# Scores of two cross attentions as three products of high and low halves over 32 partitions

## The diff under test

q is no longer masked. It is kept as two halves, q_hi (rounded to the float32r type) and q_lo (the rest), and k too; k's halves exist in an even and an odd part, each multiplied by a constant column `side` that holds 1/4 (the scale) on the partitions of the even or odd heads and 0 elsewhere. Scores of one pair of heads are three products (high by low, low by high, high by high) over the pair's 32 partitions with 256 columns, even and odd head side by side.

```diff
-        side = sb("side", [P, SIDES])
+        side = sb("side", [P, 2])
-        q = [[sb(f"q{i}_{h}", [P, KT, UT]) for h in range(SIDES)] for i in range(2)]
-        k_t = [sb(f"k{i}", [P, KT, UT]) for i in range(2)]
+        q = [(sb(f"q_hi{i}", [P, KT, UT], F32R), sb(f"q_lo{i}", [P, KT, UT], F32R)) for i in range(2)]
+        k_all = sb("k_all", [P, KT, UT])
+        k_t = [(sb(f"k_hi{i}", [P, KT * UB, 2, SEQ], F32R), sb(f"k_lo{i}", [P, KT * UB, 2, SEQ], F32R))
+               for i in range(2)]
...
@@ TensorE, scores of a slot
                         if c % US == 0:
-                            pe.wait_ge(s["k_taken"], t + 1)
-                        if c % US < ROWS:
-                            pe.wait_ge(s["q_even"], ROWS * t + r + 1)
-                            pe.wait_ge(s["q_odd"], ROWS * t + r + 1)
+                            pe.wait_ge(s["q_low"], t + 1)
+                            pe.wait_ge(s["k_high"], 2 * t + 2)
+                            pe.wait_ge(s["k_low"], 2 * t + 2)
+                        pair = slice(2 * r * HD, 2 * (r + 1) * HD)
                         for m in range(KT):
-                            for o in range(2):
-                                j = 2 * m + o
-                                last = nc.tensor.matmul(ps_s[c % 2][:, j * SEQ:(j + 1) * SEQ],
-                                                        q[i][2 * r + o][:, m, cols], k_t[i][:, m, cols],
-                                                        start=True, stop=True)
+                            keys = [a[pair, m * UB + c // ROWS % UB, :, :].rearrange("p o t -> p (o t)") for a in k_t[i]]
+                            last = product(nc, ps_s[c % 2][:, m * 2 * SEQ:(m + 1) * 2 * SEQ],
+                                           [a[pair, m, cols] for a in q[i]], keys, True, True)
...
@@ ScalarE
-                def even_heads(t, i, pairs):
-                    ac.wait_ge(s["q_scaled"], t + 1)
-                    for r in pairs:
-                        nc.scalar.activation(q[i][2 * r][:], q_all[:], ACT.Copy,
-                                             scale=side[:, 2 * r:2 * r + 1]).then_inc(s["q_even"], 1)
+                        last = nc.scalar.activation(q[i][0][:, m, :], ps_f[1][:, m * UT:(m + 1) * UT], ACT.Identity,
+                                                    bias=b_q[:, m:m + 1])
+                    last.then_inc(s["q_high"], 1)
+
+                def keys_high(t, i):
+                    ac.wait_ge(s["k_taken"], t + 1)
+                    for o in range(2):
+                        nc.scalar.activation(k_t[i][0][:, :, o, :], k_all[:].rearrange("p k (b t) -> p (k b) t", t=SEQ),
+                                             ACT.Copy, scale=side[:, o:o + 1]).then_inc(s["k_high"], 1)
...
-                    for half in range(2):
-                        if ahead(c, 6 + half):
-                            even_heads(t + 1, (c // US + 1) % 2, (2 * half, 2 * half + 1))
+                    if ahead(c, 6):
+                        keys_high(t + 1, (c // US + 1) % 2)
...
@@ VectorE
-                def odd_heads(t, i, pairs):
-                    dve.wait_ge(s["q_scaled"], t + 1)
-                    for r in pairs:
-                        nc.vector.tensor_scalar(q[i][2 * r + 1][:], q_all[:], side[:, 2 * r + 1:2 * r + 2], None,
-                                                ALU.mult).then_inc(s["q_odd"], 1)
+                def query_low(t, i):
+                    dve.wait_ge(s["q_high"], t + 1)
+                    for m in range(KT):
+                        last = nc.vector.scalar_tensor_tensor(
+                            out=q[i][1][:, m, :], in0=ps_f[1][:, m * UT:(m + 1) * UT], scalar=b_q[:, m:m + 1],
+                            in1=q[i][0][:, m, :].bitcast(F32), op0=ALU.add, op1=ALU.subtract)
+                    last.then_inc(s["q_low"], 1)
+
+                def keys_low(t, i, o):
+                    dve.wait_ge(s["k_high"], 2 * t + o + 1)
+                    nc.vector.scalar_tensor_tensor(
+                        out=k_t[i][1][:, :, o, :], in0=k_all[:].rearrange("p k (b t) -> p (k b) t", t=SEQ),
+                        scalar=side[:, o:o + 1], in1=k_t[i][0][:, :, o, :].bitcast(F32), op0=ALU.mult,
+                        op1=ALU.subtract).then_inc(s["k_low"], 1)
...
-                    for half in range(2):
-                        if ahead(c, 6 + half):
-                            odd_heads(t + 1, (c // US + 1) % 2, (2 * half, 2 * half + 1))
+                    if ahead(c, 5):
+                        query_low(t + 1, (c // US + 1) % 2)
+                    for o in range(2):
+                        if ahead(c, 6 + o):
+                            keys_low(t + 1, (c // US + 1) % 2, o)
...
-    at = {"side": np.kron(np.eye(P // 16), np.ones((16, 1))).astype(np.float32)}
+    at = {"side": np.kron(np.tile(np.eye(2), (4, 1)), np.full((16, 1), 16 ** -0.5)).astype(np.float32)}
```

More of the change, by code:

```diff
@@ L794, in cross_attention @@
         b_v, b_o = sb("b_v", [P, DM]), sb("b_o", [P, DM])
-        side = sb("side", [P, SIDES])
-        b_scaled = sb("b_scaled", [P, KT])
+        side = sb("side", [P, 2])
         context = sb("context", [P, UB, DM])
@@ L806, in cross_attention @@
         cnt = (sb("cnt_hi", [P, KT, UT], F32R), sb("cnt_lo", [P, KT, UT], F32R))
-        q_all = sb("q_all", [P, KT, UT])
-        q = [[sb(f"q{i}_{h}", [P, KT, UT]) for h in range(SIDES)] for i in range(2)]
-        k_t = [sb(f"k{i}", [P, KT, UT]) for i in range(2)]
+        q = [(sb(f"q_hi{i}", [P, KT, UT], F32R), sb(f"q_lo{i}", [P, KT, UT], F32R)) for i in range(2)]
+        k_all = sb("k_all", [P, KT, UT])
+        k_t = [(sb(f"k_hi{i}", [P, KT * UB, 2, SEQ], F32R), sb(f"k_lo{i}", [P, KT * UB, 2, SEQ], F32R))
+               for i in range(2)]
         v = sb("v", [P, 2, UB, HEADS, VW])
@@ L821, in cross_attention @@
         ps_o, ps_p = ps("o"), ps("p")
-        names = ("w_loaded w_high w_low side_set variance_ready scale_ready cn_loaded cn_turned cn_high "
-                 "cn_low k_ready k_taken v_ready v_taken xn_ready bias_added xn_turned xn_high xn_low q_ready q_scaled "
-                 "q_even q_odd scores_ready scores_taken scores_masked shift_ready probs_ready probs_turned "
+        names = ("w_loaded w_high w_low variance_ready scale_ready cn_loaded cn_turned cn_high "
+                 "cn_low k_ready k_taken v_ready v_taken xn_ready bias_added xn_turned xn_high xn_low q_ready q_high "
+                 "q_low k_high k_low scores_ready scores_taken scores_masked shift_ready probs_ready probs_turned "
                  "probs_copied heads_ready mixed_ready mixed_turned mixed_high mixed_low out_ready x_updated "
@@ L919, in turn @@
                         pe.wait_ge(s["v_taken"], t)
-                        pe.wait_ge(s["q_scaled"], t)
+                        pe.wait_ge(s["q_low"], t)
                     for bank, source, turned in ((ps_f[0], context, "cn_turned"), (ps_f[1], xn, "xn_turned")):
@@ L1031, in _ @@
                 nc.scalar.preload_act_table(ACT.Exp)
-                ac.wait_ge(s["side_set"], 1)
                 def turned_high(t):
@@ L1039, in turned_high, with take @@
                                              ACT.Copy).then_inc(s[high], 1)
-                def take(t, i):
+                def take(t, i, first=False):
                     if not masked:
                         ac.wait_ge(s["k_ready"], t + 1)
+                        if not first:
+                            ac.wait_ge(s["k_low"], 2 * t)
                         for m in range(KT):
-                            last = nc.scalar.activation(k_t[i][:, m, :], ps_f[0][:, m * UT:(m + 1) * UT], ACT.Identity,
+                            last = nc.scalar.activation(k_all[:, m, :], ps_f[0][:, m * UT:(m + 1) * UT], ACT.Identity,
                                                         bias=b_k[:, m:m + 1])
@@ L1049, in take @@
                     for m in range(KT):
-                        last = nc.scalar.activation(q_all[:, m, :], ps_f[1][:, m * UT:(m + 1) * UT], ACT.Identity,
-                                                    bias=b_scaled[:, m:m + 1], scale=HD ** -0.5)
-                    last.then_inc(s["q_scaled"], 1)
-                def even_heads(t, i, pairs):
-                    ac.wait_ge(s["q_scaled"], t + 1)
-                    for r in pairs:
-                        nc.scalar.activation(q[i][2 * r][:], q_all[:], ACT.Copy,
-                                             scale=side[:, 2 * r:2 * r + 1]).then_inc(s["q_even"], 1)
+                        last = nc.scalar.activation(q[i][0][:, m, :], ps_f[1][:, m * UT:(m + 1) * UT], ACT.Identity,
[6 more added lines that the diff above has]
+                                             ACT.Copy, scale=side[:, o:o + 1]).then_inc(s["k_high"], 1)
                 def front(t):
                     turned_high(t)
-                    take(t, 0)
-                    even_heads(t, 0, range(ROWS))
+                    take(t, 0, True)
+                    keys_high(t, 0)
```

(23 more changed lines are left out.)

## The computation

```python
x = x + state_space(layernorm(x))
x = x + cross_attention_0(layernorm(x), ctx, ctx)            # x0
x = x + mixture(layernorm(x))
x = x + self_attention(layernorm(x))
x = x + cross_attention_1(layernorm(x), ctx, ctx, mask, pad) # x1
x = x + routed_experts(layernorm(x))

def cross_attention(Q, K, V, ...):
    q = split_heads(Q @ Wq.T + bq)
    k = split_heads(K @ Wk.T + bk)
    v = split_heads(V @ Wv.T + bv)
    scores = einsum('bhqd,bhkd->bhqk', q, k) / sqrt(16)
    # x1 only: masked by padding and by the causal mask
    probs = softmax(scores)
    out = einsum('bhqk,bhkd->bhqd', probs, v)
    return merge_heads(out) @ Wo.T + bo
```

## The kernel as it stood

| What | Before |
| --- | --- |
| median of 3 runs | 2234.47 us (2230.86 to 2234.52) |
| profiled execution, own time | 2231.94 us |
| its span | 2230.1 us |
| TensorE matmul busy | 1722.9 us, 77% |
| TensorE weight load busy | 1580.9 us, 71% |
| VectorE busy | 1560.5 us, 70% |
| ScalarE busy | 1253.1 us, 56% |
| GpSimd busy | 805.6 us, 36% |
| TensorE busy, 700 to 860 us (in x0) | 148.86 us of 160, granted clock 1.00 |
| TensorE busy, 1580 to 1760 us (in x1) | 162.70 us of 180, granted clock 0.98 |

### Its profile

How to read it: one execution, slowest core, us unless ns; L and a number is a source line. 1 busy time by engine, 2 the same in 40 slices (tenths; PEclk the granted TensorE clock), 3 DMA queues, 4 the chain that set the end, 5 groups by cost and what they waited for, 6 DMA issues and landing times. The chain is left out here.

```text
span 2230.1 us, 34135 instructions
## 1 busy us (share of the span) xinstructions
PE 1722.9 (77%) x12269; PEld 1580.9 (71%) x12269; DVE 1560.5 (70%) x2378; ACT 1253.1 (56%) x2388; POOL 805.6 (36%) x427
## 2 busy tenths in 40 slices
PE   5465756655669997999999978996898954999980
PEld 2355545545669996889999976885888844999980
DVE  3998989989956665447767565665767654767756
ACT  4577766756535554447888633332544424888860
POOL 2988887787610000140000143442333344000005
PEclk8786868777789998999999998997999966999995
DMA  5001000001010002035666338001000016665623
GB/s 178 29 30 38 30 29 29 30 30 37 10 38 11 9 5 83 20 107 194 216 222 208 115 101 295 0 0 40 11 10 9 0 47 227 219 223 205 219 96 106
DMA packets 91799, 195.54 MB, mean 88 GB/s; under 512 B 16848, under 2 KB 66640, under 8 KB 80016
## 3 DMA queue, kind: packets, MB, share of 16 engines
q1 hardware_dynamic: 73952, 165.86, 21.7%
q0 software_dynamic: 6144, 16.79, 2.3%
q10 hardware_dynamic: 11568, 11.14, 1.5%
HBM read 150.37 MB, written 43.38 MB: 87 GB/s over the span
## 5 line engine op out<-in xcount | busy, mean ns | idle before, releaser
L87 PE MATMUL e_u<-e_xnt_lo,e_w_hi 128*128 128x256 f32 (+1 forms) x800 | 255.5, 319 | 32.9 <-DVE e_w_lo L2188 14.7
L384 PE MATMUL m_ps_t<-ident,m_h 128*128 128x128 f32 x512 | 102.5, 366 | 219.3 <-DVE m_h L686 189.2
L88 PE MATMUL e_a<-e_w_hi,e_hid_lo 128*128 128x256 f32 x928 | 262.8, 283 | 0.0
L87 PE MATMUL e_a<-e_w_lo,e_hid_hi 128*128 128x256 f32 x928 | 262.7, 283 | 0.0
L89 PE MATMUL e_a<-e_w_hi,e_hid_hi 128*128 128x256 f32 x928 | 262.6, 283 | 0.0
L384 PEld LDWEIGHTS m_ps_t<-ident,m_h 128*128 128x128 f32 x512 | 81.4, 188 | 232.8 <-DVE m_h L686 201.6
L88 PE MATMUL e_u<-e_xnt_hi,e_w_lo 128*128 128x256 f32 (+1 forms) x800 | 242.7, 303 | 0.0
L89 PE MATMUL e_u<-e_xnt_hi,e_w_hi 128*128 128x256 f32 (+1 forms) x800 | 242.2, 303 | 0.0
L671 DVE RECIPROCAL m_quot<-m_quot 128x512 f32<-128x512 f32 x64 | 212.8, 3331 | 27.6 <-POOL m_quot L266 27.3
L1738 DVE TENSOR_TENSOR e_hid_lo<-e_hid,e_hid_hi 128x256 fp32r<-128x256 f32 (+1 forms) x216 | 108.7, 504 | 172.9 <-ACT e_hid_hi L1554 170.7
L1547 ACT ACTIVATE e_hid<-e_u,e_b 128x256 f32<-128x256 f32 (+1 forms) x216 | 115.8, 536 | 138.6 <-PE e_u L89 136.6
(11 more groups left out here) (388 smaller groups left out, 4886.2 us busy)
## 6 DMA issues: line engine op xcount, KB each, us to landing
e_raw<-in_e_W SPq DMA_DIRECT2D x90, 1024.0 KB, 4.8
m_b_all<-m_rows SPq DMA_DIRECT2D x32, 512.0 KB, 3.6
regions<-zeros SPq DMA_DIRECT2D x1, 16384.0 KB, 53.3
sorted_out<-e_block_out ACTq DMA_DIRECT2D x42, 256.0 KB, 2.2
e_block_in<-regions SPq DMA_DIRECT2D x23, 256.0 KB, 3.3
e_b<-in_e_b SPq DMA_DIRECT2D x45, 128.0 KB, 5.0
sorted_in<-zeros SPq DMA_DIRECT2D x1, 4864.0 KB, 18.4
e_block_in<-sorted_in SPq DMA_DIRECT2D x19, 256.0 KB, 5.4
```

Of the source, the lines that this page charges most:

```text
L87: nc.tensor.matmul(out, lh, rl, start=first, stop=False, skip_group_check=skip)
L88: nc.tensor.matmul(out, ll, rh, start=False, stop=False, skip_group_check=skip)
L384: last = nc.tensor.transpose(ps_t[:, b // 2, left:left + P], h[:, at, k, c, b * P:(b + 1) * P], ident[:])
```

## Measured

The kernel now needs 11.6% more time.

The change made the kernel slower: 2492.24 us (2490.65 to 2493.23) against 2234.47 us, ratio 1.1157 with a 95% interval of 1.1138 to 1.1177. That is 258 us more, outside the predicted 2238 to 2290 us.

A forecast was written before the change was run, and what follows sets the result against it. TensorE was taken to set the pace in both cross attentions. Net +2.8 and +1.8 us per change of unit, times 7, gave +32 us, less some 4 us: 2264 us, 8 in 10 between 2238 and 2290.

The forecast's parts named there:

- +32 and -4 us: Changes of unit in both cross attentions: net +2.8 and +1.8 us, times 7, is +32; some 4 less at last units.
- The step that failed: Score products in both cross attentions: one over 32 partitions counted like one over 128, six taking 0.7 us per slot.
- The chain at the changes of unit: New units' scores wait for k's low parts: TensorE waits about 4.7 us more, 3.7 us in the unmasked stage.
- The saving of the scores: Scores in both cross attentions: 0.2 to 0.25 us of TensorE saved in each of 128 slots, at most about 30 us.
- The rival: Changes of unit: VectorE and ScalarE run ahead, hiding the chain; scores' saving stays, giving 2206 us; faster given 0.14.

## Review

### Why the prediction was wrong

The prediction had the direction and missed the size: it said 30 us slower, and it was 258 us. (Its own terms, +32 and -4 us, add up to 28.) "Slower" came true mostly through a cause that it had not named. In the measured differences:

| Step, each from the kernel before it | us | difference |
| --- | --- | --- |
| the kernel before | 2235.2 | |
| three float32r products over 128 partitions, k's halves made only for the first unit of each cross attention | 2218.0 | -17 |
| the same over 32 partitions | 2413.2 | +195 |
| k's halves made for every unit (the whole change) | 2492.2 | +79 |

- **The main cause: the granted clock under products over 32 partitions.** In the two cross attentions the mean clock fell from 1.00 and 0.98 to 0.61, so TensorE ran mostly at 1.2 and not at 2.4 GHz, and it is the engine that sets the pace there. The partitions alone do it: the kernel before, with nothing changed but its float32 products cut to the 32 partitions that hold data, took 2453.4 us, 218 us more than before, with TensorE busy in 321.94 of 323 us and the clock at 0.62. Put the other way round, the change with its products over all 128 partitions (heads of one parity then add up, so the scores are no head's own) took 2327.3 us, 165 us less.
- **The step that failed** is the sentence "I count a product over 32 partitions like one over 128". For the duration at one clock it is right: at the full clock products of the one and of the other kind both follow each other after 0.12 us. The Trainium skill, in "TensorE: Matmul & The Clock Gate", section "Why this matters for your kernels", says that a single product with 32 rows takes the time of one with 128; the traces agree, but for some 0.09 us more at each change between the two kinds. What the prediction left out is that the clock itself depends on it. The same page of the Trainium skill, in its part "The HAM clock gate", says that the clock is set by how busy TensorE has recently been. Here TensorE's records were busy in 4.00 of every 4.00 us from 728 to 756 us, and the clock stayed at 0.50; it rose only in the projections over 128 partitions that followed. So busy time as the profile records it isn't what keeps the clock up in this kernel, and the measurement decides.
- **The chain at the changes of unit: the waits were right, their price too small.** The prediction said that VectorE and ScalarE finish k's halves late, because they stand behind q's low part and an exponential, and that TensorE waits about 3.7 to 4.7 us more at each of 14 changes. At one change in the trace TensorE waited 1.21 us for the mixed heads and 1.90 us for k's second low part. Over both cross attentions these two waits sum to 51.5 us (22.8 and 28.7), where the kernel before had 7.2 us for the mixed heads: about 3 us more at each change, a little under the prediction. With 128 partitions the chain cost 109 us (2327.3 against 2218.0 us with k's halves made only for each first unit). These waits differ by 45 us, TensorE's whole idle time in the two stretches by 36 us; another 68 us are its busy time for the same work (436 against 369 us), and they are the clock's, which fell to half at the changes of unit (1.26 us busy in 4 us, then 0.50 for the next 12 us with TensorE busy again in nearly all of them) and returned later in the unit.

  Over 32 partitions, where the clock was mostly down already, the chain cost 79 us, 49 us of idle and 31 us of busy time. The prediction priced a wait by its own length only; with 128 partitions and the chain alone the time, 2327.3 us, would still lie above its range. With k's high halves moved ahead of the exponential, the kernel over 128 partitions took 2307.8 us, 20 us less: the exponential was one link of the chain, not all of it.
- **The saving of the scores: its direction was right, its size not reached.** Predicted were at most 30 us from six products at 0.12 us in place of eight passes. With the clock up and k's halves out of the way 17 us were gained (TensorE's busy time in the two cross attentions fell by 23 us, 391 to 369), and that includes the work of the masked copies and of k's halves that also fell away.
- **The rival**, that the new work hides and the kernel comes to 2206 us, lay close to what the kernel took when the chain and the 32 partitions were both taken away (2218.0 us), and far from the change as it was made.

What stays open: why the clock falls with 32 partitions. It may be the number of partitions or the change between 32 and 128 that comes with them twice in every slot; no run kept the one without the other, and no run tried 64. The self attention of the same program makes its scores over 64 partitions and was granted the full clock (1.00 from 1400 to 1420 us of the kernel before), but they take 1.6 of every 11.4 us there, among projections of 256 and 512 columns, so that settles neither.

### What to carry to other kernels

Where TensorE sets the pace, read its granted clock beside its busy time before and after a change to the shape of its products: a product cut to fewer partitions took no less time here, and it left a fully busy engine mostly at half clock (2453 us in place of 2235 us, for the same scores). Zeros in the unused partitions, as in the masked copies of q, weren't waste here. And price a new wait of TensorE by what the clock does afterwards as well: new waits that left TensorE idle for 36 us more went with 109 us of time.

### What the runs showed of the hardware that was not expected

- TensorE busy without a gap at half clock: 28 us on end (728 to 756 us in the changed kernel). With the products over 32 partitions, k's halves made only for each first unit and so no new wait at the changes of unit, the clock fell from 1.00 to 0.57 and 0.50 between 756 and 768 us while TensorE's busy time was 4.00 of 4 us in each window. Before that fall it had made scores over 32 partitions, transposes and the products with v of 17 columns. In all three kernels over 32 partitions, every rise within the two cross attentions came in a run of projections over 128 partitions with 256 columns (at 757.5 us in the changed kernel).
- A change between 32 and 128 partitions costs time in both directions. After the last score product over 32 partitions the transposes over 128 partitions started 0.20 us later at the full clock (719.48 to 719.68 us), where over 128 partitions they started 0.12 us later (717.55 to 717.67 us in the run with all partitions). From a projection over 128 partitions to scores over 32 it was 0.21 us (758.77 to 758.98 us of the changed kernel). At half clock it was 0.34 us either way, against 0.21 us without a change. The Trainium skill, in "TensorEngine Tiling (Array Packing)", section "Key Properties", says that a change of tiling mode drains TensorE; these rows agree, at 0.08 to 0.09 us for each change at the full clock and 0.13 us at half clock. With two changes in each of 128 slots that is an estimated 22 to 33 us of the 195 us between 2218.0 and 2413.2 us; the rest goes with the clock.
